# A reduction that writes over its PSUM bank, and SBUF buffers shrunk or shared, in a fused transformer kernel

**Profile.** How to read it: one execution, slowest core, us unless ns; L and a number is a source line. 1 busy time by engine, 2 the same in 40 slices (tenths; PEclk the granted TensorE clock), 3 DMA queues, 4 the chain that set the end, 5 groups by cost and what they waited for, 6 DMA issues and landing times.

```text
span 3356.1 us, 53379 instructions
## 1 busy us (share of the span) xinstructions
PE 3243.7 (97%) x17904; PEld 1816.7 (54%) x17904; DVE 2545.3 (76%) x5573; ACT 1758.6 (52%) x2230; POOL 2276.9 (68%) x1681
## 2 busy tenths in 40 slices
PE   5999999999999999999999999999999999999997
PEld 4675555555555555555555555555555555555553
DVE  6887887776877767776777768777777767777785
ACT  4784444455554555455554554555544555555543
POOL 3225776677767767777767767677767767677773
PEclk9999999999999999999999999999999999999998
DMA  2223222221232112221222222321122212322120
GB/s 92 83 68 110 57 57 70 82 62 41 51 94 64 46 45 82 79 57 45 57 85 69 50 51 66 88 61 47 47 82 76 50 47 69 87 64 57 41 64 17
DMA packets 334238, 214.76 MB, mean 64 GB/s; under 512 B 178500, under 2 KB 278980, under 8 KB 332932
## 3 DMA queue, kind: packets, MB, share of 16 engines
q1 hardware_dynamic: 324460, 176.73, 20.9%
q10 hardware_dynamic: 9504, 34.61, 2.6%
HBM read 173.16 MB, written 37.02 MB: 63 GB/s over the span
## 4 chain that ended last, share of the span: by engine, by line
PE 82%; ACT 8%; DVE 5%; issue 2%; POOL 1%; DMA 0%; SPq 0%; ACTq 0%; POOLq 0%; DVEq 0%
PE pv L604 26%; PE sc L590 24%; PE mxp L574 8%; PE sc L551 8%; ACT probs L901 5%; PE sc L629 4%; PE sc L636 2%; PE sc L612 2%; PE sc L643 2%; PE sc L562 1%; PE sc L563 1%; PE sc L564 1%; PE sc L666 1%; PE sc L661 1%; DVE k_lo L1064 1%
## 5 line engine op out<-in xcount | busy, mean ns | idle before, releaser
L1246 POOL TENSOR_TENSOR acc<-acc,probs 128x512 f32<-128x512 f32 x1024 | 1440.0, 1412 | 491.4 <-ACT probs L901 387.2
L1094 DVE CUSTOM_DVE_ANT_0 junk<-mxp,c_all 128x512 f32<-128x512 f32 x2048 | 1328.0, 688 | 336.2 <-PE mxp L574 328.8
L901 ACT ACTIVATE probs<-sc 128x1024 f32<-128x1024 f32 x1024 | 1029.1, 1026 | 430.1 <-PE sc L590 346.5
L604 PE MATMUL pv<-probs,v_slot 128*64 128x512 f32 x4096 | 935.4, 598 | 0.0
L1123 DVE TENSOR_TENSOR acc<-acc,probs 128x512 f32<-128x512 f32 x512 | 700.5, 1368 | 64.0 <-POOL acc L1239 25.8
L1239 POOL TENSOR_TENSOR acc<-probs 128x512 f32<-128x512 f32 x256 | 324.4, 1289 | 330.3 <-ACT probs L901 330.3
L604 PEld LDWEIGHTS pv<-probs,v_slot 128*64 128x64 f32 x4096 | 271.3, 136 | 502.0 <-issue 488.5
L574 PE MATMUL mxp<-k_hi,q_hi 64*128 64x512 f32 x2048 | 486.0, 433 | 1.3 <-issue 1.3
L590 PE MATMUL sc<-q_hi,k_hi 64*128 64x512 f32 x2048 | 444.2, 421 | 37.9 <-DVE k_lo L1081 15.8
L590 PE MATMUL sc<-q_row,k_row 64*128 64x512 f32 x2048 | 412.9, 390 | 0.3 <-DMA q_row<-m_hi 0.3
L590 PE MATMUL sc<-q_hi,k_lo 64*128 64x512 f32 x2048 | 412.0, 391 | 0.0
(11 more groups left out here) (201 smaller groups left out, 3333.2 us busy)
## 6 DMA issues: line engine op xcount, KB each, us to landing
c_all<-c_scratch SPq DMA_DIRECT2D x128, 512.0 KB, 4.3
v_scratch<-st_val ACTq DMA_DIRECT2D x64, 512.0 KB, 2.7
v_slot<-v_scratch SPq DMA_DIRECT2D x128, 256.0 KB, 3.4
rb<-reciprocal_scratch SPq DMA_DIRECT2D x126, 256.0 KB, 4.1
q_row<-m_hi SPq DMA_DIRECT2D x1024, 0.5 KB, 2.0
w_raw<-in_W_qkv SPq DMA_DIRECT2D x64, 128.0 KB, 2.8
hid<-route_scratch SPq DMA_DIRECT2D x8, 1024.0 KB, 6.7
w_raw<-in_W_r SPq DMA_DIRECT2D x64, 64.0 KB, 2.7
```

The source lines that it names most:

```text
L604: last = nc.tensor.matmul(pv[64 * h:64 * h + 64, :], v_slot[:, s, kt, 64 * h:64 * h + 64], probs[:, i, h, :], start=(kt == 0), stop=(kt == 7))
L901: nc.scalar.activation(probs[:, step % 4, :, :], sc[:, r:r + 2, :], ACT.Exp, scale=SCALE).then_inc(exp_done, 1)
L1094: nc.vector.tensor_tensor_reduce(junk[:, (at + h) % 3, :], mxp[:, (at + h) % 3, :], c_all[:, h, c * HALF:(c + 1) * HALF], -1.0, 3.0e38, AL ...
L1246: nc.gpsimd.tensor_tensor(acc[:, n % 2, half, h, :], acc[:, n % 2, half, h, :], probs[:, i, h, :], ALU.add).then_inc(add_done[half][h], 1)
```

**Old kernel.**

| what | before |
|---|---|
| time, median of 3 runs | 3358.9 us (3357.46 to 3358.94) |
| profiled execution: its own time, and its span | 3357.85 us, 3356.1 us |
| busy share: PE, DVE, ACT, POOL | 97%, 76%, 52%, 68% |
| chain that ended last: PE, ACT, DVE, POOL | 82%, 8%, 5%, 1% |
| granted TensorE clock, mean | 0.995 |
| stretch 0 to 258 us (norm, router, experts): PE busy | 210.57 us |
| stretch 258 to 280 us (values of stage 0): PE busy | 19.93 us |
| stretch 280 to 3280 us (attention): PE busy, DVE busy | 2960.54 us, 2292.92 us |

**Computes.**

```python
xn = _layernorm(x)                       # x: (2, 1024, 128)
h = xn
for i in range(4):                       # 16 heads of 64
    q, k, val = split(h @ W_qkv[i]); kr = r @ W_r[i]
    AC = einsum('bqhd,bkhd->bhqk', q + u, k)
    BD = einsum('bqhd,khd->bhqk', q + v, kr)
    prob = softmax((AC + BD) * inv_sqrt_d)
    vec = einsum('bhqk,bkhd->bqhd', prob, val)
    h = layer_norm(h + vec @ W_o[i], ln1_g[i], ln1_b[i])
    ff = relu(h @ W_ff1[i] + b_ff1[i]) @ W_ff2[i] + b_ff2[i]
    h = layer_norm(ff, ln2_g[i], ln2_b[i])
return x + h * silu(expert_ffn(xn))      # top 2 of 8 experts
```

**Patch.** The reduction writes its elementwise result over the bank that it has just read, and no longer to an SBUF buffer; only the one column per query is used later. The staging of values has two halves of a row in place of two rows, so each chunk is stored by itself: 128 stores of 256 KB in place of 64 of 512 KB, and a chunk waits for the store of the chunk two before it, where it waited for the store two rows (four chunks) before. The zeros that GpSimd adds are one column, broadcast. The norms at both ends use the value slots, and the last inputs land in the buffers of the value weights.

```diff
-        zeros = sb("zeros", [128, HALF])
+        zeros = sb("zeros", [128, 1])
-        junk = sb("junk", [128, 3, HALF])
-        st_val = sb("st_val", [128, 2, SEQ])
+        st_val = sb("st_val", [128, 2, HALF])
-        xtok = sb("xtok", [128, 2, 4, 128])
+        xtok = v_slot[:, :, 0:4, :]
-        st_x, st_g = st_val[:, 0, :], st_val[:, 1, :]
+        st_x, st_g = wv_raw[:, :], raw(wv_hi[:, :])
...
-                    sp.wait_ge(v_out[i], 64 * s + 32 * (part + 1))
+                    sp.wait_ge(v_out[i], 128 * s + 64 * (part + 1))
...
                 act.wait_ge(v_mm, i + 1)
-                if c == 0:
-                    need(act, v_out[t % 2], 16 * (4 * s + t // 2))
-                nc.scalar.activation(st_val[:, t % 2, c * HALF:(c + 1) * HALF], src, ACT.Copy).then_inc(v_ev, 1)
-                if c:
-                    act.wait_ge(v_ev, i + 1)
-                    act.dma_start(v_dram[s % 2, t], st_val[:, t % 2, :]).then_inc(v_out[t % 2], 16)
+                need(act, v_out[c], 16 * (8 * s + t))
+                nc.scalar.activation(st_val[:, c, :], src, ACT.Copy).then_inc(v_ev, 1)
+                act.wait_ge(v_ev, i + 1)
+                act.dma_start(v_dram[s % 2, t, :, c * HALF:(c + 1) * HALF], st_val[:, c, :]).then_inc(v_out[c], 16)
...
-                    nc.vector.tensor_tensor_reduce(junk[:, (at + h) % 3, :], mxp[:, (at + h) % 3, :], c_all[:, h, c * HALF:(c + 1) * HALF],
+                    nc.vector.tensor_tensor_reduce(mxp[:, (at + h) % 3, :], mxp[:, (at + h) % 3, :], c_all[:, h, c * HALF:(c + 1) * HALF],
                                                    -1.0, 3.0e38, ALU.add, ALU.min,
                                                    mx[:, half, h, j, c:c + 1]).then_inc(mx_red, 1)
...
-                nc.gpsimd.tensor_tensor(w_hi[:, :, :], w_raw[:, :, :], zeros[:, 0:384].rearrange("p (a n) -> p a n", a=3),
+                nc.gpsimd.tensor_tensor(w_hi[:, :, :], w_raw[:, :, :], zeros[:, :].unsqueeze(2).broadcast_to([128, 3, 128]),
                                         ALU.add).then_inc(split_chain, 1)
...
-                    nc.gpsimd.tensor_tensor(e_w[s][0][:, i * HALF:(i + 1) * HALF], raw_w[i], zeros[:, :],
+                    nc.gpsimd.tensor_tensor(e_w[s][0][:, i * HALF:(i + 1) * HALF], raw_w[i], zeros[:, :].broadcast_to([128, HALF]),
                                             ALU.add).then_inc(ew_chain, 1)
```

More of the change, by code:

```diff
@@ L452, in _ @@
                     for i in range(2):
-                        sp.wait_ge(v_out[i], 64 * STAGES)
+                        sp.wait_ge(v_out[i], 128 * STAGES)
                     final_inputs(0)
@@ L1191, in _ @@
                 ts = slice(i * HALF, (i + 1) * HALF)
-                last = nc.gpsimd.tensor_tensor(xn_hi[:, ts], xn[:, ts], zeros[:, :], ALU.add)
+                last = nc.gpsimd.tensor_tensor(xn_hi[:, ts], xn[:, ts], zeros[:, :].broadcast_to([128, HALF]), ALU.add)
             last.then_inc(xn_chain, 1)
@@ L1211, in split_wv @@
                 if piece < 2:
-                    nc.gpsimd.tensor_tensor(wv_hi[:, cs], wv_raw[:, cs], zeros[:, :], ALU.add).then_inc(wv_chain, 1)
+                    nc.gpsimd.tensor_tensor(wv_hi[:, cs], wv_raw[:, cs], zeros[:, :].broadcast_to([128, HALF]), ALU.add).then_inc(wv_chain, 1)
                 else:
```

**After the run.** Change in run time: +0.55%.

The changed kernel took 3375.3 us (median of 5 runs, 3374.85 to 3376.45), the kernel before 3357.46 us beside it: a ratio of 1.0055, 95% interval 1.0042 to 1.0068. It is slower by about 18 us. The predicted range ended at 3374 us.

What follows compares the result with a forecast made beforehand. TensorE, busy 97% of the span, was taken to set the time, with VectorE behind it with slack. The sum was 3358.9 + 4 us from the staging + 0 to 1 us elsewhere, about 3363 us, range 3354 to 3374.

Steps and rivals of the forecast that it cites:

- VectorE runs behind TensorE with slack: Reductions: VectorE idles 336.2 us, nearly all waiting for TensorE's maximum products, so slower reductions would hardly delay TensorE.
- mostly taken up: Eight reductions of a round: an estimated 0.5 us more per round, which VectorE's idle time would mostly absorb.
- 60 ns was assumed: Each reduction of 688 ns: writing 512 columns to PSUM instead of SBUF was estimated to take 60 ns more.
- 0 to 4 us: Reductions writing to PSUM: the cost counted for their delay, 0 to 4 us.
- 0 to 1 us for everything but the staging: Final sum: all effects elsewhere than the staging of values were given 0 to 1 us.
- the values of stage 0: Staging ahead of the first unit's scores: rows slow from 2.73 to about 3.0 us, ending about 4 us later.
- the lower of the two bounds used: Staging stores: a landing was taken as between 2.0 and 2.7 us, by the smallest and the full store.
- the extra stores: Later stages: halves were stored a round earlier, so no wait; extra issues fall in ScalarE's slack, counted as nothing.
- The one-column zeros: Zeros that GpSimd adds, as one broadcast column: counted as nothing, together with the shared buffers.
- The way to a faster kernel that had been named: Without scratch writes to SBUF, GpSimd's sums speed up, ScalarE's exponentials wait less: about 3348 us; faster by over 0.2%: 0.1.

**Why the prediction failed, point by point.**

The change was forecast as no measurable change at 3363 us (3354 to 3374); it took 3375.3 us beside 3357.46 us. The main cause of the outcome is that a reduction which writes its elementwise result over its PSUM bank frees that bank later, 0.758 us after its start in place of 0.699 us, and TensorE waits for exactly such a release once in every round. With this one line changed alone the kernel before took 3376.97 us beside 3358.09 us, 18.9 us more; with it alone undone the changed kernel took 3356.35 us.

**The step that failed: "VectorE runs behind TensorE with slack", so that later reductions would be "mostly taken up".** The size of the delay came out as assumed, though no row of the kernel before stood behind it: 60 ns was assumed, 59 ns was measured. What becomes of the delay was the error. The forecast argued from VectorE's 336 us of idle time ahead of the reductions and from the 1.3 us of idle time of TensorE's products. Both are averages or models of the wrong thing. VectorE's idle time lies ahead of the reductions of the first two pairs of a round (309 us in the units after the first), and little of it ahead of the last two (22 us). Within a round four pairs of products go through three banks, and the second product of the last pair stands until the first reduction of the third pair is done. The records show TensorE start within 0.07 us of that release in 249 of 252 such places before the change, and in 251 after it. There was no slack to take anything up, and each place cost 0.075 us more (34.7 less 15.8 us, over 252): 18.9 us, where 0 to 4 us had been counted, and where the forecast's sum then held only 0 to 1 us for everything but the staging. Of the 0.075 us, 0.059 us is the later release itself; the rest lies at places where that reduction itself starts later, behind those before it (its start is 0.81 us behind that of the one before it, in place of 0.78 us, medians). The idle figure of 1.3 us misled because a matmul that is held up inside a pipelined pair still counts as busy: the sign to look for was the distance between the starts of its two products, 0.05 us at the last pair of a round before the change (median), beside 0.003 us at the first.

With only the first reduction of each round's third pair, one in eight, written to SBUF, and the other seven still over their banks, the kernel took 3360.1 us. So it is neither VectorE's total time nor the traffic to PSUM in proportion, which would have given back about 2.4 us; 15.2 us came back.

The Trainium skill, Perfetto Trace Analysis, section Optimizing Scalar/DVE Operations, puts VectorE's overhead of data access at about 60 ns for SBUF and about 125 ns for PSUM. The 65 ns between the two are near what this case's trace shows: the accumulator read that follows the write went from 83 to 142 ns. The Trainium skill calls these engine-busy times and says that the profiled latency is about twice as long, because the half in which the write is acknowledged overlaps with the next instruction. The trace fits the half that overlaps: the two reductions of a pair still start 0.616 us apart (median of both kernels), so the difference sits in the completion and not in the rate.

**The staging came to the size that was forecast, not in the way, and the match is in part luck.** About 4 us were forecast for the values of stage 0, from half buffers that come free later: 3.0 us for a row of two chunks in place of 2.73 us. From the first copy of values to the first exponential it took 20.94 us before and 25.37 us after, 4.4 us more. Rows did not slow to 3.0 us: they start 2.71 to 2.83 us apart, and a half row's store landed in 2.0 us, the lower of the two bounds used. But ScalarE now waits for stores at nearly every chunk, where before only the last row did. Its timeline after, two chunks, and the last copy:

```profile
261.29 0.60 ACT L858 ACTIVATE st_val<-pv 128x512 f32<-128x512 f32 x1 [1.07 <-DMA v_scratch<-st_val]
261.92 0.33 ACTq L860 DMA_DIRECT2D v_scratch<-st_val  x1
262.35 0.60 ACT L858 ACTIVATE st_val<-sc 128x512 f32<-128x512 f32 x1 [0.46 <-DMA v_scratch<-st_val]
...
277.90 0.60 ACT L858 ACTIVATE st_val<-sc 128x512 f32<-128x512 f32 x1 [2.26 <-DMA v_scratch<-st_val]
```

Where TensorE made rows faster than the stores take them, at the first (1.83 us before, 2.73 us after) and at the last, the time went; the last copy alone waited 2.26 us. In the later stages the extra stores had been counted as nothing, and no copy waits for a store there. By the medians staging and shared buffers cost 6.6 us (3356.35 us with everything but the reductions changed, less 3349.73 us with the zeros alone), so about 2 us may lie there; this was not followed up.

**The one-column zeros were counted as nothing, and that missed a gain.** With them alone the kernel before fell to 3349.73 us, 8.4 us less. GpSimd's four first sums took 5.01 us in place of 5.92 us, and the router's first comparison on VectorE, which starts after them, 3.21 us in place of 4.11 us. The Trainium skill, SBUF — State Buffer, section Who interferes with whom, says that a VectorE instruction with two inputs in SBUF contends with a GpSimd instruction that reads SBUF. The trace agrees: both inputs of that comparison are the router's logits in SBUF, and it runs beside a GpSimd difference that reads SBUF, for 3.04 us before and, as the difference now ends earlier, for 2.13 us with the column; behind the difference it takes another 1.07 and 1.08 us. No run has the comparison without GpSimd beside it. How the rest of the gain comes about stays open.

The medians of the parts add up: 18.9 us more for the reductions alone, 8.4 us less for the zeros alone, and 6.6 us for the staging and the shared buffers, 17.1 us together, where 17.8 us were measured. As the 6.6 us is itself a difference of two of these medians, this shows only that the loss in the reductions adds to the rest. The way to a faster kernel that had been named, GpSimd's sums running faster without the write to SBUF, did not show: they took 1423 ns after and 1412 ns before.

Left open: whether the later release comes from a PSUM destination as such or from writing the very bank that is being read. All eight banks are in use, and a write to another bank was not tried.

**What to carry to other kernels.**

Slack is a property of one wait, not of an engine: before an instruction that frees a buffer is made later, look for the consumer that starts right behind its release, even where the page calls that consumer busy. A pair of matmuls that is longer than its neighbours of the same form (0.56 us beside 0.40 us here) can be such a wait; the starts of its two products tell (0.05 us apart here, and 0.003 us at a pair of 0.50 us that waits for nothing). And a scratch output that nobody reads is not free: here writing it to SBUF freed the bank 59 ns sooner than writing it over the bank, and most of the loss (15.2 of 18.9 us) hung on the one reduction in eight that was waited for.

**What the runs showed of the hardware that was not expected.**

- A GpSimd sum of 128x384 elements whose second operand is one broadcast column took 827 ns in place of 1013 ns (means of 64).
- VectorE's accumulator read took 142 ns behind a reduction that wrote over its PSUM bank and 83 ns behind one that wrote to SBUF (means), in the kernel that mixes both.
